# Three candidate banks in turn in the dense GRU stage, and the LayerNorm scaling of the next group inside the readout

### What is the reference?

```python
h = jnp.maximum(_layernorm(x, axis=-1), 0.0)
x = x + _L0_gnn_ref(h, edge_index, W, a)          # attention over incoming edges
h = jnp.maximum(_layernorm(x, axis=-1), 0.0)
features = h                                      # the second layer, _L1_gnn_ref
for _ in range(3):
    t = jnp.einsum('nd,kod->kno', h, W_et) + b_et[:, None, :]
    a = jax.ops.segment_sum(t[etypes, src], dst, num_segments=n_nodes)
    gi = a @ W_ih.T + b_ih
    gh = h @ W_hh.T + b_hh
    ir, iz, in_ = jnp.split(gi, 3, axis=1)
    hr, hz, hn = jnp.split(gh, 3, axis=1)
    r = jax.nn.sigmoid(ir + hr)
    z = jax.nn.sigmoid(iz + hz)
    n = jnp.tanh(in_ + r * hn)
    h = (1.0 - z) * n + z * h
gate = jax.nn.sigmoid(jnp.concatenate([h, features], axis=1) @ i_w.T + i_b)
x = x + gate * (h @ j_w.T + j_b)
```

### What was edited?

The eight banks of the dense stage are shared out anew: one for r, two for z and three for the candidate, the last used in turn by units q modulo 3. The candidate product now waits for the state of the unit three before it instead of two, and the r product waits for the r sigmoid of the unit directly before it. The readout's gate product uses the one r bank, so each lane waits for the gate of the lane before. The scaling of the next group's rows leaves units 8 to 11: the first lane's is done ahead of the group's last tanh, the others ahead of the readout's gates, and their transposes, the copies out of PSUM and the stores of the pairs follow into the readout.

```diff
--- before.py
+++ after.py
@@ -264,6 +264,9 @@
         hot = carve(12, T).bitcast(bf16).rearrange("p (b t) -> p b t", b=2)
 
         banks = [bank(f"bank{i}") for i in range(8)]
+
+
+        r_bank, z_banks, n_banks = banks[0][:, 0:T], [banks[1 + i][:, 0:T] for i in range(2)], [banks[3 + i][:, 0:T] for i in range(3)]
 
         weights_in = sem("weights_in")
         order_in = sem("order_in")
@@ -426,7 +429,6 @@
             return g * MMG + within
 
         assert ET == NG
-        NORM_AT = 8
         STATS_AT = 2
 
         TABLE_AT = {0: (0,), 1: (1,), 7: (2,), 8: (3,), 9: (4,), 10: (5,), GU - 1: (6, 7, 8, 9)}
@@ -513,10 +515,11 @@
                     for l in range(LANES):
                         alone(sp, d_h_copied, g * 8 + ((s - 1) * LANES + l + 1), sp_passed)
                         move_rows(sp, h_tiles[s][g * LANES + l, :, :], HO[:, l % 2, :], d_h_stored[l % 2])
-                        if s == 2 and not last:
-                            store_pairs(g + 1, 1 - par, l)
-                for l in range(LANES - 1):
-                    store_out(g, l)
+                for l in range(LANES):
+                    if not last:
+                        store_pairs(g + 1, 1 - par, l)
+                    if l:
+                        store_out(g, l - 1)
 
 
                 move_rows(sp, f_tiles[g, :, :, :], rows4(zero_rows[:]), slots_zeroed)
@@ -943,11 +946,11 @@
                     dve.wait_ge(d_gate, lane(g, l))
                     dve.wait_ge(d_mm, mm_count(g, STEPS, l, 1))
                     need(dve, d_o_turned, g * LANES + (l - 1))
-                    v.scalar_tensor_tensor(out=Qo[:, b, :], in0=banks[3 * b + 1][:, 0:T], scalar=jbias[:, 0:1],
+                    v.scalar_tensor_tensor(out=Qo[:, b, :], in0=z_banks[b], scalar=jbias[:, 0:1],
                                            in1=Gt[:, b, :], op0=ALU.add, op1=ALU.mult).then_inc(d_q, 1)
                     if l >= 1:
                         residual(g, par, l - 1)
-                    if l == 2 and isinstance(g, int) and g == 0:
+                    if l == 3 and isinstance(g, int) and g == 0:
                         slot_columns()
 
             def residual(g, par, l):
@@ -963,7 +966,7 @@
                 b = l % 2
                 dve.wait_ge(d_mm, mm_count(g, s, l, 2))
                 dve.wait_ge(d_r, unit(g, s, l))
-                v.scalar_tensor_tensor(out=banks[3 * b + 2][:, 0:T], in0=banks[3 * b + 2][:, 0:T], scalar=bias_h[:, 2:3],
+                v.scalar_tensor_tensor(out=n_banks[q % 3], in0=n_banks[q % 3], scalar=bias_h[:, 2:3],
                                        in1=Rg[:, b, :], op0=ALU.add, op1=ALU.mult).then_inc(d_m, 1)
                 if q >= 1:
                     finish_unit(g, par, (q - 1) // LANES, (q - 1) % LANES)
@@ -973,7 +976,7 @@
 
                 dve.wait_ge(d_z, unit(g, s, l))
                 dve.wait_ge(d_n, unit(g, s, l))
-                n_bank = banks[3 * b + 2][:, 0:T]
+                n_bank = n_banks[(s * LANES + l) % 3]
                 v.scalar_tensor_tensor(out=n_bank, in0=Zg[:, b, :], scalar=1.0, in1=n_bank,
                                        op0=ALU.subtract, op1=ALU.mult).then_inc(d_take, 1)
                 dve.wait_ge(d_take, unit(g, s, l))
@@ -1231,12 +1234,12 @@
 
                 need(act, d_m, g * GU + (q - 1))
                 act.wait_ge(d_mm, mm_count(g, s, l, 0))
-                a.activation(Rg[:, b, :], banks[3 * b][:, 0:T], ACT.Sigmoid, bias=bias_g[:, 0:1]).then_inc(d_r, 1)
+                a.activation(Rg[:, b, :], r_bank, ACT.Sigmoid, bias=bias_g[:, 0:1]).then_inc(d_r, 1)
                 act.wait_ge(d_mm, mm_count(g, s, l, 1))
 
                 need(act, d_take, g * GU + (q - 1))
                 need(act, d_keep, g * GU + (q - 1))
-                a.activation(Zg[:, b, :], banks[3 * b + 1][:, 0:T], ACT.Sigmoid, bias=bias_g[:, 1:2]).then_inc(d_z, 1)
+                a.activation(Zg[:, b, :], z_banks[b], ACT.Sigmoid, bias=bias_g[:, 1:2]).then_inc(d_z, 1)
                 if q >= 1:
                     tanh_of(g, (q - 1) // LANES, (q - 1) % LANES)
 
@@ -1244,18 +1247,20 @@
                 for s in range(STEPS):
                     for l in range(LANES):
                         dense_unit(g, par, s, l)
-                        if NORM_AT <= s * LANES + l < NORM_AT + LANES and not last:
-                            dense_norm(g + 1, 1 - par, s * LANES + l - NORM_AT)
-                        if s == STEPS - 1 and l >= 2 and not last:
-                            feature_copy(g + 1, 1 - par, l - 2)
+                if not last:
+                    dense_norm(g + 1, 1 - par, 0)
                 tanh_of(g, STEPS - 1, LANES - 1)
                 for l in range(LANES):
                     b = l % 2
+                    if l and not last:
+                        dense_norm(g + 1, 1 - par, l)
                     act.wait_ge(d_mm, mm_count(g, STEPS, l, 0))
                     need(act, d_q, g * LANES + (l - 1))
-                    a.activation(Gt[:, b, :], banks[3 * b][:, 0:T], ACT.Sigmoid, bias=ibias[:, 0:1]).then_inc(d_gate, 1)
-                    if l < 2 and not last:
-                        feature_copy(g + 1, 1 - par, l + 2)
+                    a.activation(Gt[:, b, :], r_bank, ACT.Sigmoid, bias=ibias[:, 0:1]).then_inc(d_gate, 1)
+                    if l and not last:
+                        feature_copy(g + 1, 1 - par, l - 1)
+                if not last:
+                    feature_copy(g + 1, 1 - par, LANES - 1)
 
             for l in range(LANES):
                 dense_norm(0, 0, l)
@@ -1430,37 +1435,40 @@
                             else:
                                 pe.wait_ge(d_h_copied, g * 8 + i)
                             turn_out(Hd[:, l, :]).then_inc(d_h_turned, 1)
-                        for k, (used, from_readout) in enumerate(((d_r, d_gate), (d_z, d_q), (d_h, d_h))):
-
-                            if q >= 2 or k == 2:
-                                need(pe, used, g * GU + (q - 1))
-                            else:
-                                need(pe, from_readout, g * LANES + (l - 1))
-                            m.matmul(banks[3 * b + k][:, 0:T], Whh[:, k, :], state, start=True, stop=True).then_inc(d_mm, 1)
+                        if q:
+                            pe.wait_ge(d_r, g * GU + q)
+                        else:
+                            need(pe, d_gate, g * LANES)
+                        m.matmul(r_bank, Whh[:, 0, :], state, start=True, stop=True).then_inc(d_mm, 1)
+                        if q >= 2:
+                            pe.wait_ge(d_z, g * GU + (q - 1))
+                        else:
+                            need(pe, d_q, g * LANES + (l - 1))
+                        m.matmul(z_banks[b], Whh[:, 1, :], state, start=True, stop=True).then_inc(d_mm, 1)
+                        need(pe, d_h, g * GU + (q - 2))
+                        m.matmul(n_banks[q % 3], Whh[:, 2, :], state, start=True, stop=True).then_inc(d_mm, 1)
                         if q == 0 and not (isinstance(g, int) and g == 0):
                             readout_rows(g - 1, LANES - 1)
-                        if s == STEPS - 1 and l >= 2 and not last:
-                            turn_in(g + 1, 1 - par, l - 2)
                 for l in range(LANES):
                     b = l % 2
                     pe.wait_ge(d_h, unit(g, STEPS - 1, l))
-                    if l >= 2:
-                        pe.wait_ge(d_gate, g * LANES + (l - 1))
+                    if l:
+                        pe.wait_ge(d_gate, g * LANES + l)
                     else:
-                        pe.wait_ge(d_r, g * GU + (GU - 1 + l))
-                    m.matmul(banks[3 * b][:, 0:T], Wi[:, 0, :], Hd[:, l, :], start=True, stop=False)
-                    m.matmul(banks[3 * b][:, 0:T], Wi[:, 1, :], Fd[:, par * LANES + l, :], start=False, stop=True).then_inc(d_mm, 1)
+                        pe.wait_ge(d_r, g * GU + GU)
+                    m.matmul(r_bank, Wi[:, 0, :], Hd[:, l, :], start=True, stop=False)
+                    m.matmul(r_bank, Wi[:, 1, :], Fd[:, par * LANES + l, :], start=False, stop=True).then_inc(d_mm, 1)
                     if l >= 2:
                         pe.wait_ge(d_q, g * LANES + (l - 1))
                     else:
                         pe.wait_ge(d_z, g * GU + (GU - 1 + l))
-                    m.matmul(banks[3 * b + 1][:, 0:T], Wj[:], Hd[:, l, :], start=True, stop=True).then_inc(d_mm, 1)
-                    if l < 2 and not last:
-                        turn_in(g + 1, 1 - par, l + 2)
+                    m.matmul(z_banks[b], Wj[:], Hd[:, l, :], start=True, stop=True).then_inc(d_mm, 1)
                     if l >= 1:
                         readout_rows(g, l - 1)
-                    if l == 1 and isinstance(g, int) and g == 0:
-                        slot_columns()
+                    if not last:
+                        turn_in(g + 1, 1 - par, l)
+                if isinstance(g, int) and g == 0:
```

(1 more changed line is left out.)

### Where does the old version spend its time?

How to read it: one execution, slowest core, us unless ns; L and a number is a source line. 1 busy time by engine, 2 the same in 40 slices (tenths; PEclk the granted TensorE clock), 3 DMA queues, 4 the chain that set the end, 5 groups by cost and what they waited for, 6 DMA issues and landing times. The chain is left out here.

```text
span 2696.3 us, 36503 instructions
## 1 busy us (share of the span) xinstructions
PE 2251.5 (84%) x7534; PEld 1230.1 (46%) x7534; DVE 1810.9 (67%) x3162; ACT 1360.2 (50%) x2429; POOL 1666.9 (62%) x1678
## 2 busy tenths in 40 slices
PE   6999999999999999999935555549996998688886
PEld 2444444444444444444423333326663665454544
DVE  4666565666666566566537777759995998566664
ACT  5766676776677677667612322215452444122222
POOL 3335665565666556565267777747765774666775
PEclk9999999999999999999966666669998999888888
DMA  3445554444434444444234434412221222111211
GB/s 118 128 120 114 110 130 121 119 129 118 123 116 132 119 121 127 119 124 118 89 88 115 117 109 114 114 44 54 56 54 37 61 56 51 41 43 47 50 48 43
DMA packets 263787, 251.74 MB, mean 93 GB/s; under 512 B 67112, under 2 KB 203329, under 8 KB 263738
## 3 DMA queue, kind: packets, MB, share of 16 engines
q1 hardware_dynamic: 203490, 206.22, 27.1%
q0 software_dynamic: 59200, 44.60, 7.6%
q10 hardware_dynamic: 1048, 0.40, 0.1%
HBM read 84.79 MB, written 166.80 MB: 93 GB/s over the span
## 5 line engine op out<-in xcount | busy, mean ns | idle before, releaser
L1439 PE MATMUL bank<-arena,Whh 128*128 128x500 f32 x1800 | 862.7, 600 | 46.4 <-DVE arena L981 29.8
L730 POOL TENSOR_TENSOR arena<-arena 128x500 f32<-128x500 f32 x300 | 373.4, 1245 | 484.1 <-ACT arena L1239 480.7
L1439 PEld LDWEIGHTS bank<-arena,Whh 128*128 128x128 f32 x1800 | 304.0, 191 | 430.6 <-DVE arena L981 243.2
L824 POOL DMA_INDIRECT work<-h_rows,row_stage x300 | 399.3, 1331 | 139.8 <-POOL row_stage L821 69.9
L966 DVE SCALAR_TENSOR_TENSOR bank<-bank,bias_h,arena 128x500 f32<-128x500 f32 x300 | 224.1, 747 | 334.4 <-PE bank L1439 294.3
L777 POOL DMA_INDIRECT arena<-h_rows,row_stage x200 | 255.5, 1278 | 94.4 <-issue 48.5
L1545 PE MATMUL bank<-work,Wet 128*128 128x500 f32 x600 | 274.4, 602 | 24.5 <-DVE work L1112 24.5
L1234 ACT ACTIVATE arena<-bank,bias_g 128x500 f32<-128x500 f32 x300 | 203.8, 679 | 144.1 <-PE bank L1439 144.1
L977 DVE SCALAR_TENSOR_TENSOR bank<-arena,bank 128x500 f32<-128x500 f32 x300 | 202.9, 676 | 40.4 <-ACT bank L1220 38.0
L1413 PEld LDWEIGHTS bank<-ident,arena 128*125 128x125 f32 x1200 | 174.4, 188 | 117.9 <-issue 116.6
L1239 ACT ACTIVATE arena<-bank,bias_g 128x500 f32<-128x500 f32 x300 | 204.4, 681 | 37.6 <-PE bank L1439 33.2
(11 more groups left out here) (183 smaller groups left out, 4106.3 us busy)
## 6 DMA issues: line engine op xcount, KB each, us to landing
h_rows<-arena SPq DMA_DIRECT2D x100, 448.0 KB
h_rows<-arena SPq DMA_DIRECT2D x200, 224.0 KB
arena<-in_x SPq DMA_DIRECT2D x100, 224.0 KB
out<-arena SPq DMA_DIRECT2D x100, 224.0 KB
h_rows<-work SPq DMA_DIRECT2D x75, 224.0 KB
work<-slot_type SPq DMA_DIRECT2D x25, 250.0 KB, 4.2
work<-slot_dst SPq DMA_DIRECT2D x24, 250.5 KB, 3.5
h_rows<-zero_rows SPq DMA_DIRECT2D x25, 224.0 KB
```

The costliest lines, as they stand in the source:

```text
L730: p.tensor_tensor(Keep[:, l % 2, :], Zg[:, l % 2, :], Fd[:, par * LANES + l, :] if s == 0 else Hd[:, l, :], ALU.mult).then_inc(d_keep, 1)
L824: p.indirect_dma_start(HG[:, b, j * D:(j + 1) * D], None, h_rows[t], bass.IndirectOffsetOnAxis(ap=row_stage[:, b, 0, j:j + 1], axis=0),).t ...
L1439: m.matmul(banks[3 * b + k][:, 0:T], Whh[:, k, :], state, start=True, stop=True).then_inc(d_mm, 1)
```

### How fast was the old version?

| what | value |
|---|---|
| time, median of 3 runs (lowest to highest) | 2695.45 us (2695.34 to 2695.67) |
| the profiled execution's own time | 2698.1 us |
| its span in the profile | 2696.3 us |
| busy share of the span: TensorE, VectorE, ScalarE, GpSimd | 84%, 67%, 50%, 62% |
| busy in 200 to 1200 us, inside the dense stage: TensorE, VectorE, ScalarE, GpSimd | 947.15, 621.01, 706.25, 612.19 us |
| granted TensorE clock in 200 to 1200 us | 1.00 of full speed |
| bytes moved in 200 to 1200 us | 121 GB/s |

### Did it help?

New time over old: 0.9687, so faster.

The changed kernel takes 2610.28 us in the median (2607.31 to 2615.27) against 2695.39 us before: a ratio of 0.9687, 95% interval 0.9673 to 0.9700, so 85.1 us faster. The profiled execution has a span of 2606.5 us. TensorE's clock is granted at 1.00 of full speed in 200 to 1200 us, as before.

A forecast was written before the change was run, and what follows sets the result against it. TensorE was taken as the nearest limit, held below its pace by waits: 5.4 us ended less 2.2 new gives 3.2 us per group, over 24.5 groups 78 us, so 2,617 us, range 2,594 to 2,650.

The forecast's parts named there:

- The mechanism: In the units, a third candidate bank lets the product wait for the unit three before, ending the wait on the state update.
- The new waits in the readout: Per group 2.2 us: 0.9 at the first gate, about 0.35 at three input transposes, 0.3 elsewhere.
- a cost in the readout only: ScalarE's scaling, 6.6 us per group, moves into the readout, where a lane asks ScalarE for 2.97 us against TensorE's 2.95.
- the r sigmoid would be hidden: With one r bank, the next r product waits for a sigmoid that runs while z and the candidate are multiplied; no size.
- The part at the input transposes: In the readout, new waits of about 0.35 us at three input transposes, whose copy now follows the gate.
- the wait at the first gate: In the readout, a new wait of 0.9 us per group at the first gate, which follows a scaling.
- The 0.3 us put down for elsewhere: New waits of 0.3 us per group outside the first gate and the three input transposes.
- The waiting that was to end: About 5.4 us per group, most in the units: 52.6 us a group against 47.2 us of TensorE work.
- The strongest counter-case: ScalarE paces the readout; its 6.6 us fall on the path against 4.3 saved: 2.3 us more per group, 2,752 us.
- The milder loss: Pair stores, now bunched with the output stores, delay the input rows for the next statistics; no size given.

### Why was the prediction right?

2,617 us were forecast and 2610.28 measured. The mechanism held: the repeated wait for the candidate's bank ended. The sum was less exact than its result. The new waits in the readout were put too high, so that a steady group gained 3.77 us instead of 3.2; and some of that was lost again to transfers in two groups, a loss that the prediction named but gave no price. That these two errors partly offset each other is luck.

**The main cause.** A group of the dense stage runs twelve units (three GRU steps of four lanes) and a readout of four lanes. The kernel is 85.1 us faster because a third PSUM bank for the candidate ended a wait that repeated in unit after unit. With two banks a candidate product could not start before the state of the unit two back was written, and a unit took 3.32 us where TensorE's own six passes and a transpose take 2.95. With three banks a unit takes 2.95 us, and the weight loads of the unit's products waited 9.4 us in 1,000 for the state update instead of 185.2. With the old banks, and only the scaling moved, a unit still took 3.32 us and the kernel 2704.19 us, 7 us more than before. The Trainium skill, page "Perfetto Trace Analysis", section "Optimization Strategy", says that the same gap repeating on the engine that should be saturated can mean too little SBUF or PSUM for the next tile; this trace agrees, with 3.32 against 2.95 us.

**The move of the scaling was needed, but gained nothing by itself.** The prediction priced it as a cost in the readout only. What it did not say is what would have happened with the scaling left in place: ScalarE then needs 3.70 to 4.16 us per unit in the last units of a group, more than TensorE, and with the new banks alone the kernel took 2643.5 us, 53.7 us of gain instead of 85.1. That ScalarE's time was the reason was shown by shortening it: the same kernel with the scaling of a lane in one instruction instead of four took 2572.66 us. That kernel leaves out each row's own factors and keeps the order of everything else. ScalarE was easy to overlook in the kernel before: over the last three units its r sigmoids, 3.70 to 4.16 us apart, fell 1.9 us behind the pace of 3.32, but the candidate's multiplies only 0.5 us; the rest went into slack between the engines. So the move collects 31 us that the bank alone could not, and costs 7 us when the bank is not there.

**One r bank is free in the units, but not in the readout.** It was expected that the r sigmoid would be hidden behind the z and candidate products. In the units it was: of 20.3 us that TensorE idled ahead of the r product's weights in 1,000 us, 20.1 were issue. In the readout the second lane's gate product needs the same bank and waits for the first lane's gate, which stands behind a scaling on ScalarE: the first two lanes are 3.41 us apart with 2.95 us of work. With the short scaling back in the units, and the one r bank kept, they are 2.95 us apart. So the single bank costs 0.46 us a group here, and only because its reader comes late.

**The readout.** New waits of 2.2 us a group were estimated; 48.71 us of a steady group less TensorE's own 47.24 leave 1.5. The part at the input transposes was right: about 0.35 us at each of three transposes was forecast and 3.71 - 3.39 = 0.3 us measured (0.24 in every other group's third lane), and with the copy of the features issued ahead of the gate the lanes fell to 3.40, 3.46 and 3.38 us and the time to 2591.53 us. The term that was too large is the wait at the first gate, 0.9 us by the estimate and 0.46 measured. The 0.3 us put down for elsewhere did not show either. The waiting that was to end was counted about right, 5.4 us a group against 52.48 - 47.24 = 5.2, so the smaller new waits are why a steady group gained 3.77 us instead of 3.2.

**The strongest counter-case did not come.** It had ScalarE pace the readout with all 6.6 us of scaling. A lane asks ScalarE for 2.9 us, TensorE's lane has two transposes and asks for 3.39, and ScalarE still idles 1.03 us before the third lane's gate.

**What was given back.** 3.77 us over 24.5 groups would be 92 us. The medians differ by 85.1 and the two profiled executions by 89.8, so a part of the gap is spread between runs of the changed kernel (2607.31 to 2615.27 us). In the profiled pair the largest loss lies between the first gate products of the fourth and the sixth group: 3 us gained where two steady groups gain 7.5. The milder loss that was named, transfers in the way of the input rows, shows there: VectorE waited 10.3 us for input rows, against 4.4 before. It waited also for stores of output rows, which were not named: 10.7 us against 1.9. GpSimd's waits of 13.7 and 8.7 us for its table writes look larger, but in both groups VectorE, held by an output store, got to the first unit's new state only when the z product was done. That the bunched pair stores cause these waits is not shown: with the new banks, a short scaling and the pair stores in their old place, the same two groups still took 11.0 us more than that kernel's own pace of 47.24 us, against 12.7 here.

### What carries over to other kernels?

When a pipelined stage takes the same surplus in every unit, look up which product waits for which buffer: a bank worked on in place is held for the whole chain behind it and earns a third copy, while a bank that is read once, soon after its product, can do with one, as long as nothing long stands ahead of its reader (here a scaling ahead of one gate: 0.46 us a group). Before widening the bottleneck, add up every other engine's order of instructions for the units that carry extra work: an engine whose 3.70 us in three units are mostly lost in the slack of 3.32 us units becomes the limit as soon as a unit can take 2.95, so the extra work has to move or shrink at the same time. And where an engine works through a fixed order, put the instruction whose operand is there early ahead of the one that waits for a late product: swapping one copy with one gate was worth 0.84% of the time here.

### What did the runs show of the hardware?

Four ScalarE instructions over 125 x 128 elements take 1.54 us from the first to the start of what follows, and one over 125 x 512 elements, in the kernel with the short scaling, 0.71 us. Three instructions more cost 0.83 us for the same elements, 0.28 each; for four that is 1.1 of the 1.54 us. The Trainium skill, page "ScalarE: Activation LUTs", section "What ACT_TABLE_LOAD costs", gives about 280 ns and 0.833 ns an element for an instruction with a bias in a column, 93 ns more for a scale in a column, and 93 ns of overlap between neighbours. An estimate by that page is 4 x 0.387 = 1.55 us for the four and 0.71 for the one; the trace agrees, with 1.54 and 0.71.

Busy time misled on TensorE: in 200 to 1200 us of the kernel before it was busy for 947.15 us, some 5% below full, while 5.2 of the 52.5 us of a group, 10%, were waiting. The starts of its products told it, and the kernel whose groups take 47.24 us shows 440.00 of 440.00 us.
